# Four graph layers in one kernel: the last layer reads half of its edges' values from a column kept on the chip, and adds its column sums in bfloat16 parts

### What does this kernel compute?

```python
h = jnp.maximum(_layernorm(x, axis=-1), 0.0)
x = x + _L3_gnn_ref(h, adj, L3_gnn_w_self, L3_gnn_w_neigh)

def _L3_gnn_ref(node_feats, adj_matrix, w_self, w_neigh):
    adj_f = adj_matrix.astype(node_feats.dtype)
    s = adj_f @ node_feats[:, 0]
    has_neigh = jnp.sum(adj_matrix, axis=1) > 0
    s = jnp.where(has_neigh, s, jnp.zeros_like(s))
    neigh_term = s[:, None] * jnp.sum(w_neigh, axis=1)[None, :]
    return jax.nn.relu(node_feats @ w_self.T + neigh_term)
```

### Which lines change?

In each pass only the first 20 chunks (`recs[0]`) are gathered. For the other 20 (`recs[1]`) the column is loaded once as 32 x 128 float32 and split into three bfloat16 parts. The index j is split into a = j // 128 and b = j % 128. A one-hot of a is turned by a matmul with the identity, copied from PSUM by ScalarE, and a second matmul with the three parts puts the right row of the column into PSUM; VectorE multiplies that by a one-hot of b and sums, group by group of four chunks. `place`, `hot` and `masked` become bfloat16, the values are split into three bfloat16 parts, and the sums are 96 columns wide, folded to 32 at the end. The first pass stands outside the loop: its five picks are placed between the own tiles from tile 12 on. A pass's gathers begin when the values of the pass before have been taken.

The diff, with the removed lines left out (they stand in the kernel before), and the existing helper that the new lines call:

```diff
@@ -1662,58 +1662,90 @@
 
 def column_sums(nc, m, sem, psum, edges, table, sums):
 
...
+    q = {n: sem(f"l3_{n}") for n in ["taken0", "taken1", "column_in", "column_split", "hot_ready", "picked", "picks_kept", "chosen", "used",
+                                     "values_taken", "masked", "columns_done", "clear", "h_ready", "turned", "hT_ready", "product", "own_ready"]}
     rec_in = [sem(f"l3_rec_in{b}") for b in range(2)]
...
+    landed = sem("l3_gathered")
+    column = psum[7][:, 0:3 * NT]
+    bank_pick, bank_chosen = psum[4], psum[5:7]
+    before = 12
     with ExitStack() as ctx:
         def sb(name, shape, dt=F32):
             return ctx.enter_context(nc.sbuf_tensor("l3_" + name, shape, dt))
         recs = [sb(f"rec{b}", [P, PAD2, WORDS], I32) for b in range(2)]
...
+        at = [0]
+        def far(columns, dt=F32):
+            size = columns if dt == F32 else columns // 2
+            t = m.far_rows[:, at[0]:at[0] + size]
+            at[0] += size
+            return t if dt == F32 else t.bitcast(dt)
+        G = far(PAD2)
+        place = [far(PAD2 * P, BF16) for b in range(2)]
+        pick = [far(GROUP * P) for i in range(2)]
+        prod = [far(GROUP * P) for i in range(2)]
+        tile_f = sb("tile", [P, 2 * PAD2])
+        hot = [sb(f"hot{b}", [P, PAD2 * NT], BF16) for b in range(2)]
+        hot_a = sb("hot_a", [P, PAD2 * NT], BF16)
+        picks = [sb(f"picks{i}", [NT, GROUP * P], BF16) for i in range(2)]
+        column_rows = sb("column_rows", [NT, P])
+        column_rest = sb("column_rest", [NT, P])
+        column_s = sb("column_s", [NT, 3 * P], BF16)
+        j_f = sb("j", [P, PAD2])
+        a_i = sb("a_i", [P, PAD2], I32)
+        a_f = sb("a", [P, PAD2])
+        b_f = sb("b", [P, PAD2])
+        value = sb("value", [P, PAD2])
+        value_s = sb("value_s", [P, PAD2 * 3], BF16)
+        value_rest = sb("value_rest", [P, PAD2])
+        masked = [sb(f"masked{b}", [P, PAD2 * 3 * NT], BF16) for b in range(2)]
+        none = sb("none", [P, 3 * NT], BF16)
         hb = [sb(f"hb{i}", [P, D]) for i in range(2)]
         hT = [sb(f"hT{i}", [P, D]) for i in range(2)]
 
...
+        def total_passes(eng, passes):
+            eng.reg_load(passes, m.double_passes[0:1, 0:1])
+            return eng.snap(passes, min_val=2, max_val=MAX_DOUBLE)
+
+        def opening(tile, pick_of, choose):
+
+            for T in range(before):
+                tile(T)
+            T = before
+            for k in range(SETS2):
+                pick_of(k)
+                for i in range(2):
+                    tile(T + i)
+                choose(k)
+                for i in range(2, 4):
+                    tile(T + i)
+                T += 4
 
         with nc.Block() as block:
             @block.sync
             def _(sp):
                 with sp.register("l3_passes") as passes:
...
+                    n = total_passes(sp, passes)
+                    sp.dma_start(column_rows[:, :], table.rearrange("(a b) o -> a (b o)", b=P)).then_inc(q["column_in"], 16)
+                    with sp.Fori(0, n) as it:
                         for b in range(2):
...
+                            sp.wait_ge(q[f"taken{b}"], it + 1)
                             sp.sem_inc(m.tick, 1)
                             sp.dma_start(recs[b][:, :, :], edges[:, bass.ds(it * (2 * PAD2) + b * PAD2, PAD2), :]).then_inc(rec_in[b], 16)
 
             @block.gpsimd
             def _(pool):
                 with pool.register("l3_passes") as passes:
...
+                    n = total_passes(pool, passes)
+                    with pool.Fori(0, n) as it:
+                        pool.wait_ge(rec_in[0], it * 16 + 16)
+                        pool.sem_inc(m.tick, 1)
+                        pool.wait_ge(q["values_taken"], it + 1)
+                        pool.sem_inc(m.tick, 1)
+                        for c in range(PAD2):
+                            nc.gpsimd.indirect_dma_start(
+                                G[:, c:c + 1], None, table[:, :],
+                                bass.IndirectOffsetOnAxis(ap=recs[0][:, c, W_J:W_J + 1].bitcast(U32), axis=0),
+                                bounds_check=N - 1, oob_is_err=False).then_inc(landed, 16)
 
             @block.scalar
             def _(act):
@@ -1727,8 +1759,7 @@
                     act.wait_ge(q["product"], T + 1)
                     nc.scalar.activation(tile_of(m.hbuf, T, D), psum[2 + T % 2][:, 0:D], ACT.Copy).then_inc(q["own_ready"], 1)
 
...
+                def tile(T):
                     if T + 1 < NT:
                         h_of(T + 1)
                     act.wait_ge(q["turned"], T + 1)
@@ -1737,13 +1768,24 @@
                     nc.scalar.activation(hT[T % 2][:, :], psum[T % 2][:, 0:D], ACT.Copy).then_inc(q["hT_ready"], 1)
                     if T:
                         own_of(T - 1)
...
+
+                def keep_picks(it, k):
+                    act.wait_ge(q["picked"], it * SETS2 + (k + 1))
+                    nc.scalar.activation(picks[k % 2][:, :], bank_pick[0:NT, :], ACT.Copy).then_inc(q["picks_kept"], 1)
+
+                with act.register("l3_passes") as passes:
+                    n = total_passes(act, passes)
+                    h_of(0)
+                    opening(tile, lambda k: keep_picks(0, k), lambda k: None)
+                    own_of(NT - 1)
+                    with act.Fori(1, n) as it:
+                        for k in range(SETS2):
+                            keep_picks(it, k)
 
             @block.tensor
             def _(pe):
...
                 pe.wait_ge(q["clear"], 1)
...
+                nc.tensor.matmul(column, m.ident_h[:, :], none[:, :], start=True, stop=False)
 
                 def turn(T):
                     i = T % 2
@@ -1765,56 +1806,143 @@
                     for c in range(2):
                         last = nc.tensor.matmul(psum[2 + i][:, 0:D], hT[i][:, c * P:c * P + P], m.S3T[:, c, :], start=(c == 0), stop=(c == 1))
                     last.then_inc(q["product"], 1)
+
+                def pick_of(it, k):
+                    if k == 0:
+                        pe.wait_ge(q["hot_ready"], it + 1)
+                    else:
+                        pe.wait_ge(q["picks_kept"], it * SETS2 + k)
+                    for u in range(GROUP):
+                        c = k * GROUP + u
+                        last = nc.tensor.matmul(bank_pick[0:NT, u * P:(u + 1) * P], hot_a[:, c * NT:(c + 1) * NT], m.ident_h[:, :], start=True, stop=True)
+                    last.then_inc(q["picked"], 1)
+
+                def choose(it, k):
+                    pe.wait_ge(q["picks_kept"], it * SETS2 + (k + 1))
+                    if k >= 2:
+                        pe.wait_ge(q["used"], it * SETS2 + (k - 1))
+                    for u in range(GROUP):
+                        for part in range(3):
+                            last = nc.tensor.matmul(bank_chosen[k % 2][:, u * P:(u + 1) * P], picks[k % 2][:, u * P:(u + 1) * P],
+                                                    column_s[:, part * P:(part + 1) * P], start=(part == 0), stop=(part == 2))
+                    last.then_inc(q["chosen"], 1)
+
+                def columns(it):
+                    for b in (1, 0):
+                        pe.wait_ge(q["masked"], it * 2 + (2 - b))
+                        for c in range(PAD2):
+                            last = nc.tensor.matmul(column, place[b][:, c * P:(c + 1) * P], masked[b][:, c * 3 * NT:(c + 1) * 3 * NT],
+                                                    start=False, stop=False)
+                    last.then_inc(q["columns_done"], 1)
+
                 with pe.register("l3_passes") as passes:
...
+                    n = total_passes(pe, passes)
+                    turn(0)
+                    pe.wait_ge(q["column_split"], 1)
+                    opening(tile, lambda k: pick_of(0, k), lambda k: choose(0, k))
+                    columns(0)
+                    with pe.Fori(1, n) as it:
+                        for k in range(SETS2):
+                            pick_of(it, k)
+                            choose(it, k)
+                        columns(it)
+                nc.tensor.matmul(column, m.ident_h[:, :], none[:, :], start=False, stop=True).then_inc(q["clear"], 1)
 
             @block.vector
             def _(dve):
                 with dve.register("l3_passes") as passes:
                     s = Steps(dve, m)
...
+                    n = total_passes(dve, passes)
+                    for name in ("taken0", "taken1"):
+                        dve.sem_inc(q[name], 1)
                     nc.vector.memset(none[:, :], 0.0).then_inc(q["clear"], 1)
+                    s.done(nc.vector.memset(G, 0.0))
+                    s.wait()
+                    dve.sem_inc(q["values_taken"], 1)
+                    dve.wait_ge(q["column_in"], 16)
+                    split3(nc, s, column_rows[:, :].rearrange("p (o w) -> p o w", o=1), column_s[:, :].rearrange("p (o k w) -> p o k w", o=1, k=3),
```

(136 more changed lines are left out.)

### Where does the old version spend its time?

One profiled execution on the slowest core, in us unless ns is written; L12 is line 12 of the kernel. 1 busy time (PEld: TensorE's weight loads), 2 busy tenths in 40 slices (PEclk: granted clock), 3 DMA queues, 4 the chain that ended last, 5 costly groups with the idle time before them and its releaser, 6 DMA issues. The chain is left out here.

```text
span 1135.4 us, 15107 instructions
## 1 busy us (share of the span) xinstructions
PE 612.2 (54%) x3134; PEld 452.2 (40%) x3134; DVE 723.7 (64%) x1750; ACT 410.1 (36%) x935; POOL 477.7 (42%) x589
## 2 busy tenths in 40 slices
PE   0187666665114583298283385196787663096330
PEld 0065444443013342244262263174566442076330
DVE  2668999999925695797997544557534555512117
ACT  0279777773005212003284543044442003283000
POOL 1124445445554076008870047200037772077760
PEclk9998887776555595598696555556898777597555
DMA  6957798883252032001110011000133220000003
GB/s 254 427 195 266 308 357 347 337 346 122 53 125 72 5 81 70 1 1 31 39 34 1 3 26 48 19 2 25 54 110 87 79 76 23 2 2 2 2 0 148
DMA packets 41678, 118.73 MB, mean 105 GB/s; under 512 B 19446, under 2 KB 29148, under 8 KB 36324
## 3 DMA queue, kind: packets, MB, share of 16 engines
q1 hardware_dynamic: 17076, 79.02, 18.0%
q0 software_dynamic: 19168, 30.18, 9.4%
q10 hardware_dynamic: 5328, 8.39, 2.0%
HBM read 107.20 MB, written 15.71 MB: 108 GB/s over the span
## 5 line engine op out<-in xcount | busy, mean ns | idle before, releaser
L1038 POOL DMA_INDIRECT l_rows<-table,l_rec_next x80 | 105.6, 1320 | 95.6 <-PE bank L1314 72.2
L1575 POOL DMA_INDIRECT far_rows<-table,l_rec x64 | 65.2, 1018 | 139.1 <-issue 138.8
L1713 POOL DMA_INDIRECT far_rows<-table,l_rec x80 | 83.6, 1045 | 73.2 <-issue 73.2
L1505 DVE TENSOR_TENSOR acc<-acc,bank 128x264 f32 (+1 forms) x160 | 57.2, 358 | 31.7 <-PE bank L1314 24.7
L1038 POOL DMA_INDIRECT hbuf<-table,l_rec_next x48 | 49.3, 1027 | 57.3 <-PE bank L1314 38.4
L671 POOL DMA_DIRECT2D table<-row x32 | 18.1, 565 | 114.6 <-ACT row L455 65.8
L1607 PE MATMUL bank<-far_rows,l_place 128*128 128x256 f32 x128 | 44.7, 524 | 33.6 <-DVE acc L1652 18.7
L1810 DVE TENSOR_TENSOR l_masked<-l_hot,far_rows 128x128 f32<-128x128 f32 x20 | 5.1, 289 | 86.8 <-DMA far_rows<-table,l_rec 86.5
L1652 DVE TENSOR_TENSOR acc<-acc,bank 128x256 f32 x80 | 33.7, 421 | 41.5 <-issue 21.9
L567 PE MATMUL bank<-W0T,row 128*128 128x272 f32 x128 | 49.8, 526 | 11.6 <-ACT row L457 11.6
L1774 PE MATMUL bank<-l_masked,far_rows 128*128 128x32 f32 x160 | 31.0, 364 | 44.6 <-DVE l_masked L1810 44.6
(11 more groups left out here) (346 smaller groups left out, 1959.2 us busy)
## 6 DMA issues: line engine op xcount, KB each, us to landing
adj_rows<-in_adj_dram SPq DMA_DIRECT2D x12, 2048.0 KB, 11.8
hbuf<-in_adj_dram SPq DMA_DIRECT2D x8, 2048.0 KB, 10.8
acc<-in_adj_dram SPq DMA_DIRECT2D x8, 2048.0 KB, 12.7
gathered_rows<-in_adj_dram SPq DMA_DIRECT2D x4, 2048.0 KB, 7.8
table<-row POOLq DMA_DIRECT2D x32, 136.0 KB, 6.5
nT<-_L_gnn_neigh_turned_dram ACTq DMA_DIRECT2D x16, 256.0 KB, 12.9
x<-in_x_dram ACTq DMA_DIRECT2D x3, 1024.0 KB, 10.7
table<-far_rows SPq DMA_DIRECT2D x3, 1024.0 KB, 3.8
```

Source lines behind the costliest of these rows:

```text
L1038: self.nc.gpsimd.indirect_dma_start(self.chunks[c], None, self.table[:, :], bass.IndirectOffsetOnAxis(ap=self.rec[:, c, W_J:W_J + 1].bitca ...
L1505: nc.vector.tensor_tensor(mine, mine, bank_sum[c % 4][:, 0:hw], ALU.add).then_inc(q["merged"], 1)
L1575: nc.gpsimd.indirect_dma_start(G[j][:, u * D:(u + 1) * D], None, table[:, :], bass.IndirectOffsetOnAxis(ap=rec[:, u, W_J:W_J + 1].bitcast( ...
L1713: nc.gpsimd.indirect_dma_start(G[:, j * GROUP + u:j * GROUP + u + 1], None, table[:, :], bass.IndirectOffsetOnAxis(ap=rec[:, u, W_J:W_J + ...
```

### How fast was the old version?

| | value |
|---|---|
| time, median of 3 runs (lowest to highest) | 1134.61 us (1132.47 to 1136.1) |
| the profiled execution's own time | 1137.01 us |
| its span | 1135.4 us |
| VectorE busy | 723.7 us (64%) |
| TensorE busy | 612.2 us (54%) |
| GpSimd busy | 477.7 us (42%) |
| ScalarE busy | 410.1 us (36%) |

### What was predicted before the run?

ScalarE's tiles were to bound the first pass, its second mask ending near 1043; second-pass gathers run to 1072, mask and matmuls to 1080 instead of 1107.5. That gains 27 us: 1107 us, 1100 to 1117 in 8 cases of 10.

### Did it help?

Change in run time: -1.4%.

The kernel takes 1118.61 us, against 1134.96 before: 0.986 of the time, 95% interval 0.984 to 0.988, so 16 us or 1.4% faster. The prediction was 1107, with 1100 to 1117 as its range. One of the changed kernel's four executions took 1742.39 us, far from the other three (1117.74 to 1118.96); the ratio leaves it out, and its cause is open. The direction holds, the gain is smaller than forecast: 1.4% is clear of noise but under 2%, so it counts as the same rather than as faster, to which the forecast gave 0.02.

A forecast was written before the change was run, and what follows sets the result against it.

The forecast's parts named there:

- the second series: GpSimd's second pass: twenty gathers and a landing take 29 us, ending at 1072.
- the order of the chain: Last layer: first pass waits for the own tiles, second pass's gathers for the first pass's last mask; the copy follows.
- the end of the first pass: First pass: ScalarE bounds the tiles, which end near 1037 with five copies of picks; the second mask ends near 1043.
- five copies: ScalarE, among the own tiles: five copies of picks at some 0.6 us add 3 us.
- the last choice: First pass: lies two tiles before the tiles' end, near 1034; its multiply and sum take about 0.7 us each.
- the tile term: ScalarE on the own tiles: 18.8 + 12.3 + 12.0 = 43.1 us from 990.6.
- The two masks: VectorE, 1,920 columns each: an estimated 2.6 us plus the split's four short operations, 3.3 us in all each.
- VectorE's work in the second pass: Twenty rows-and-picks operations, ten products and sums and a mask: 24 to 28 us with waits, about as long as the gathers.
- From the last landing to the sums: End of the second pass: the other mask, 3.3 us, and twenty matmuls with the close, some 4; copy near 1080.
- the first pass's second mask: VectorE, after the last choice near 1034, its multiply and sum and two masks: ends near 1043.

### Why the gain is 16 us and not 27

**Main cause.** The kernel is faster because 40 of 80 gathers are gone, and it gets only a third of their time because the other 40 now come in two series with a wait between them: GpSimd may start the second series only when VectorE is done with the first pass's last mask. The gain can be read from GpSimd's line alone. Forty gathers at 1.35 us are 54.0 us. The gap of 30.8 us between the series, less the usual 0.3, gives back 30.5. The remaining gathers are 1.44 us apart ((86.5 - 30.5) / 39) instead of 1.35, which gives back 3.3. That leaves 20.2 us; the series starts 1.1 later, and the way from its last start to the sums is 1.0 longer (7.6 instead of 6.6): 18.1, which is what the traces show (the sums are read at 1089.43 instead of 1107.51). That the gap is what the end waits for was shown: with buffers of their own for the second series the layer, from its first VectorE operation to that reading, took 89.2 us instead of 97.4. Even so it did not win the 54 us: it was then 27.2 us shorter than the 116.4 of the kernel before, and what came last was VectorE's own work.

**Right: what bounds, and the order of the chain.** The forecast had the first pass wait for the own tiles, the second gathers wait for the first pass's last mask, and the end wait for the gathers. All three links are in the trace. With the picks moved eight tiles forward, about 9.5 us, the layer fell by 9.4 and the kernel took 1107.17 us: the whole shift arrives at the end.

**Wrong: the end of the first pass.** This is the step that failed. The forecast took ScalarE for the engine that bounds the own tiles, so that five picks among them would cost only its copies. (In a pick TensorE turns the one-hots of `a` for four chunks, and ScalarE copies them; in the choice that follows, TensorE puts the column's rows into PSUM.) It added ScalarE's busy time, 43.1 us for the tiles and 3 for five copies, and had the last choice near 1034. VectorE could take it up only at 1044.40, 10 us later. The busy sum overlooked two things. First, tiles and picks alternate on two engines that work in strict order, two buffers deep. ScalarE waits 1.03 us for each pick with the next tile not yet prepared, TensorE then waits 1.17 us for that tile, and a pick costs the pipeline 2.33 us instead of 0.6: 11.7 for five, against 3. With ScalarE's copy moved one tile later, and nothing else, the period of four tiles and a pick fell from 7.06 to 5.98 us and the layer by 5.8 us: 1.08 us of a pick's cost was this order. Second, the 1.25 us that were left are TensorE's own matmuls for a pick and a choice, 0.40 and 0.84 us, which the forecast put at nothing; in that run TensorE was busy 24.00 of 24 us among the picks and ScalarE 20.20, so ScalarE was not what bound.

There are smaller terms. Within the layer, the first eleven tiles took 18.2 us instead of 16.0, 1.5 of it TensorE's wait for the split of the column, which the forecast left out, and behind that wait TensorE's granted clock was still 0.52 (near the lower of its two levels) from 998 to 1000, against 1.00 before; no run isolated either. Against these, the tile term was 1.7 us too long, as all 32 tiles had taken 41.4 us in the kernel before (990.60 to 1032.02).

**Too low: the second series.** The forecast had 29 us for twenty gathers and a landing, by the mean pace of the kernel before; it took 31.4. With the second pass's one-hots of rows and tiles left out, the series was 1.8 us shorter, although one gather then lost 0.7 us more to the mask. So most of the excess is VectorE's work beside the gathers, which is denser in the second pass than the kernel before had it.

**Right or too high: the rest.** The two masks were put at 3.3 us each and took 3.1 (1045.84 to 1052.08 for both). VectorE's work in the second pass was put at 24 to 28 us and took 22.7 (1052.72 to 1075.43), so it had 9.0 us to wait for the gathers instead of ending with them. From the last landing to the sums the forecast had 8 us (its terms, 3.3 for the mask and 4 for the matmuls and the close, make 7.3); it was 5.0 (1084.43 to 1089.43), and the matmuls and the close took 2.0 of it. Its own terms put the first pass's second mask at 1042, where it wrote 1043. The errors add up: 10 late from the first pass, 2.4 from the gathers, 3 back at the end, 9.4 in all between 1080 and 1089.43.

**Not tried:** the bfloat16 sums alone. By the rows they matter little here: the way from the last landing to the sums is 4.4 us before, by the last mask's start, and 5.0 after.

### What carries over to other kernels?

Work slipped into a two-deep hand-over between engines that run in order must be priced by the wait that it puts on each side, not by its busy time: here 0.6 us of copying cost 2.33. One tile's difference in the order gave back 1.1 of it; the rest was the pick's work on the other engine, so add up each engine's own work too. When a change halves the work of the bounding engine, look for what now decides when that engine may start again: with a single buffer behind a long pass, 40 gathers fewer made the layer 19.0 us shorter, and with a second buffer 27.2. And price a transfer by the pace that it has beside the neighbours it will have, not by its mean in the old kernel.

### What did the runs show of the hardware?

A gather that GpSimd issues while VectorE runs an operation with both inputs in SBUF lasts until about 0.9 us after that operation ends, where it otherwise takes 1.00 us. Three lengths show it, two of them in the timeline of the kernel after:

```profile
1069.53 0.68 DVE L1913 TENSOR_TENSOR far_rows<-iota_row,l_b 128x512 f32<-128x512 f32 x1
...
1069.98 1.11 POOL L1745 DMA_INDIRECT far_rows<-table,l_rec  x1 [0.31 <-issue]
...
1070.93 0.69 DVE L1918 TENSOR_TENSOR far_rows<-far_rows,bank 128x512 f32<-128x512 f32 x1
1071.39 1.00 POOL L1745 DMA_INDIRECT far_rows<-table,l_rec  x1 [0.30 <-issue]
...
1073.99 2.30 POOL L1745 DMA_INDIRECT far_rows<-table,l_rec  x1 [0.30 <-issue]
```

The one-hot ends at 1070.21 and the gather at 1071.09, 0.88 later. The mask of the second pass runs from 1073.27 to 1075.43, and the gather beside it ends at 1076.29, 0.86 later. In the kernel without the one-hots the mask ends at 1071.37 and its gather at 1072.24, 0.87 later. A product whose second input lies in PSUM did not delay a gather: the one at 1070.93 ran beside a gather of 1071.39 that took 1.00 us. The Trainium skill says in "SBUF — State Buffer", section "Who interferes with whom", that a VectorE instruction with two SBUF inputs contends with a GpSimd instruction that reads SBUF; the trace agrees, with these numbers. A gather that had already begun was not lengthened, and did not hold VectorE up either: beside a gather from 1063.10 to 1064.10 the one-hot at 1063.50 took its usual 0.68 us.
